# Stage one's up picks over 26 steps, half-width first query weights, and three moves around the transition

## The diff under test

`UP_SPAN` becomes a pair: stage one's 23 up picks are spread over 26 steps (29 before), stage two's stay over 29. The first query weights are rounded by ScalarE and their remainders taken by VectorE in two halves of columns (heads), with the second tile's rounding and remainder between the halves, and the query product waits for one half at a time. ScalarE builds the diagonal of `d_vec` at up step 26 of stage one, not after the up steps. It rounds stage two's third and fourth weight blocks after the branch's first tile, not at up steps 28 and 29, so that the transition's first copy stands ahead of them. In the transition VectorE takes the remainder of the second tile before the statistics of the third.

```diff
 TAIL = 2
+LATE = 4
+DIAG_AT = 26
 NTMP = 5
...
 DOWN_PICKS = [picks + AHEAD for picks in EARLY_PICKS]
-UP_SPAN = 29
+UP_SPAN = (26, 29)
 DVE_ITEMS = list(range(AHEAD_AT + NW, ITEMS))
...
     counts = list(PICKS_IN[s]) + [1] * AHEAD
-    counts += [sum(j * UP_SPAN // left == u for j in range(left)) for u in range(STEPS)]
+    counts += [sum(j * UP_SPAN[s] // left == u for j in range(left)) for u in range(STEPS)]
     assert sum(counts) == PICKS
...
         qk_low = sem("qk_low")
+        first_high = sem("first_high")
         first_low = sem("first_low")
...

-                pool.wait_ge(qk_high, j + 1)
+                pool.wait_ge(qk_high, j)
                 if j < 2:
...

+            def first_weights_high(h):
+
+                act.wait_ge(qk_in[0], 16)
+                cols = slice(h * P, h * P + P)
+                act.copy(wq[:, H, 0, :, cols], wq_raw[:, 0, :, cols]).then_inc(first_high, 1)
+
             def query_weights_high(j):
...

+            def diagonal():
+                act.wait_ge(att_in, 16 * 5)
+                for block in range(SPARE_BLOCKS - DVE_STEP, SPARE_BLOCKS):
+                    act.wait_ge(*hidden_low_done(0, block))
+                for c in range(KC):
+                    ins = act.activation(diag[:, c, :], ident[:], ACT.Copy, scale=dcol[:, c:c + 1])
+                ins.then_inc(diag_done, 1)
+
             x_rounded(0, 0)
-            query_weights_high(0)
+            first_weights_high(0)
             x_rounded(0, 1)
+            first_weights_high(1)
             query_weights_high(1)
...
                         state_matrix(MATRIX_AT.index(u - 1 - NH + LEAD))
-                    if u < STEPS - TAIL and (n := s * ITEMS + STEPS + u + NW) < STAGES * ITEMS:
+                    if s == 0 and u == DIAG_AT:
+                        diagonal()
+                    if u < STEPS - LATE and (n := s * ITEMS + STEPS + u + NW) < STAGES * ITEMS:
                         weights_high(n)
...

-                act.wait_ge(att_in, 16 * 5)
-                for block in range(SPARE_BLOCKS - DVE_STEP, SPARE_BLOCKS):
-                    act.wait_ge(*hidden_low_done(0, block))
-                for c in range(KC):
-                    ins = act.activation(diag[:, c, :], ident[:], ACT.Copy, scale=dcol[:, c:c + 1])
-                ins.then_inc(diag_done, 1)
                 for t in range(NT - 1):
...
                     branch_z(t)
+                    if t == 0:
+                        for i in range(NW - LATE, NW - TAIL):
+                            weights_high((s + 1) * ITEMS + i)
                 branch_x(NT - 1)
...

-            def query_weights_low():
-
-                dve.wait_ge(qk_high, 1)
-                parts = wq[:, :, 0, :, :]
-                dve.tensor_tensor(parts[:, L, :, :], wq_raw[:, 0, :, :], parts[:, H, :, :].bitcast(F32), ALU.subtract).then_inc(first_low, 1)
+            def first_weights_low(h):
+
+                dve.wait_ge(first_high, h + 1)
+                cols = slice(h * P, h * P + P)
+                dve.tensor_tensor(wq[:, L, 0, :, cols], wq_raw[:, 0, :, cols], wq[:, H, 0, :, cols].bitcast(F32),
+                                  ALU.subtract).then_inc(first_low, 1)

...
             x_remainder(0, 0)
-            query_weights_low()
+            first_weights_low(0)
             x_remainder(0, 1)
+            first_weights_low(1)
             statistics_in(2)
...
                 x_remainder(1, 0)
+                x_remainder(1, 1)
                 statistics(1, "ffn", 2)
-                x_remainder(1, 1)
                 branch_sum(3)
...
                 pe.wait_ge(x_low, s * NT + 2 * pair + 2)
-                if s == 0:
-                    pe.wait_ge(qk_low, 1) if h2 else pe.wait_ge(first_low, 1)
+                if s == 0 and h2:
+                    pe.wait_ge(qk_low, 1)
                 for h in heads:
+                    if s == 0 and h2 == 0:
+                        pe.wait_ge(first_low, h + 1)
                     for c in range(KC):
```

## What the kernel has to compute

```python
x = x + 0.5 * ffn(layernorm(x), Wq, keys, e_down, e_up)
x = x + attn(layernorm(x), A_factors, W_b_rank, W_b_state, W_c_rank, W_c_model, D_vec)
x = x + 0.5 * ffn(layernorm(x), Wq, keys, e_down, e_up)

def attn(u, ...):
    state = butterfly(u @ W_b_rank @ W_b_state, A_factors)
    return state @ W_c_rank @ W_c_model + D_vec * u

def ffn(x, Wq, keys, e_down, e_up):          # x: 512 tokens x 512 per core
    q1, q2 = split((x @ Wq).reshape(b, t, 4, 2, 64))
    s1, i1 = top_k(q1 . keys[:, :, 0], 8); s2, i2 = top_k(q2 . keys[:, :, 1], 8)
    scores, pk = top_k(s1[..., :, None] + s2[..., None, :], 8)      # of 64, per head
    index = take(i1 * 128 + i2, pk)                                  # 32 experts of 4096 per token
    hidden = silu(x . e_down[index]) * relu(scores)
    return sum(hidden * e_up[index])
```

## Baseline

| what | before |
| --- | --- |
| time, median of three (us) | 416.46 |
| profiled execution: its own time (us) | 415.53 |
| profiled execution: span of its slowest core (us) | 413.7 |
| TensorE matmul busy | 378.4 us (91%) |
| VectorE busy | 344.7 us (83%) |
| ScalarE busy | 225.7 us (55%) |
| GpSimd busy | 229.1 us (55%) |
| TensorE waiting before 60 us, for the remainders of `xT` | 3.8 us |
| TensorE waiting before the branch's first transpose | 3.1 us |

### Profiler output for the unedited kernel

One profiled execution on the slowest core, in us unless ns is written; L12 is line 12 of the kernel. 1 busy time (PEld: TensorE's weight loads), 2 busy tenths in 40 slices (PEclk: granted clock), 3 DMA queues, 4 the chain that ended last, 5 costly groups with the idle time before them and its releaser, 6 DMA issues.

```text
span 413.7 us, 8569 instructions; the slowest of 8 cores (408.1 to 413.7 us)
## 1 busy us (share of the span) xinstructions
PE 378.4 (91%) x2173; PEld 341.6 (83%) x2173; DVE 344.7 (83%) x843; ACT 225.7 (55%) x573; POOL 229.1 (55%) x242
## 2 busy tenths in 40 slices
PE   6798988999799999899879989999999999889995
PEld 6797978999699778677656989999998997668774
DVE  3679997877666999999976689988776798999996
ACT  2323476686476466556432313778785765546560
POOL 2766553889975878788411100023425258776971
PEclk9899989999899999999999999999999999999999
DMA  7506782775745555455460122636674552454442
GB/s 183 165 1 182 242 246 60 215 238 151 210 142 173 145 158 152 151 172 185 128 204 0 54 102 79 230 120 211 206 215 126 168 164 78 129 158 133 148 135 101
DMA packets 30064, 62.67 MB, mean 151 GB/s; under 512 B 9682, under 2 KB 10322, under 8 KB 30016
## 3 DMA queue, kind: packets, MB, share of 16 engines
q1 hardware_dynamic: 20512, 54.05, 41.5%
q0 software_dynamic: 9504, 8.08, 7.5%
HBM read 79.21 MB, written 9.44 MB: 214 GB/s over the span
## 4 chain that ended last, share of the span: by engine, by line
DVE 28%; PE 26%; issue 21%; ACT 14%; DMA 5%; POOL 4%; DVEq 1%; ACTq 1%; POOLq 0%; SPq 0%
PE B L1031 16%; ACT w L531 6%; DVE rows L861 5%; DVE B L877 5%; DMA raw<-weights 5%; ACT hot L569 4%; PE O L1079 4%; DVE w L907 3%; DVE hid L884 2%; POOL w L411 2%; PE O L1031 2%; DVE i L744 1%; PE O L1166 1%; ACT hval L576 1%; DVE v L735 1%
## 5 line engine op out<-in xcount | busy, mean ns | idle before, releaser
L1031 PE MATMUL O<-w,hs 128*128 128x512 f32 x576 | 135.1, 392 | 8.6 <-DVE hs L890 6.4
L1031 PE MATMUL B<-xT,w 128*128 128x384 f32 x768 | 140.5, 339 | 0.0
L1031 PEld LDWEIGHTS O<-w,hs 128*128 128x128 f32 x576 | 106.9, 188 | 35.5 <-issue 13.7
L1031 PEld LDWEIGHTS B<-xT,w 128*128 128x128 f32 x768 | 133.2, 190 | 0.0
L432 POOL DMA_INDIRECT rows<-experts,idx x64 | 73.9, 1155 | 75.2 <-DVE s L771 37.4
L531 ACT CAST w<-raw 128x512 fp32r<-128x512 f32 x128 | 78.7, 618 | 23.4 <-DMA raw<-weights 20.2
L907 DVE TENSOR_TENSOR w<-raw,w 128x512 fp32r<-128x512 f32 x60 | 64.2, 1070 | 6.0 <-ACT w L531 5.5
L418 POOL TENSOR_TENSOR hs<-hid,hs 128x384 fp32r<-128x384 f32 x56 | 59.1, 1062 | 16.0 <-ACT hs L608 14.1
L411 POOL TENSOR_TENSOR w<-raw,w 128x512 fp32r<-128x512 f32 x36 | 47.3, 1323 | 34.0 <-ACT w L531 33.3
L1079 PE MATMUL O<-hot 128*128 128x128 f32 x384 | 49.6, 285 | 8.2 <-ACT hot L569 8.2
L1079 PEld LDWEIGHTS O<-hot 128*128 128x128 f32 x384 | 47.9, 199 | 10.3 <-issue 10.3
(11 more groups left out here) (100 smaller groups left out, 387.9 us busy)
## 6 DMA issues: line engine op xcount, KB each, us to landing
raw<-weights SPq DMA_DIRECT2D x64, 512.0 KB
lows<-w SPq DMA_DIRECT2D x16, 512.0 KB, 5.7
w<-lows SPq DMA_DIRECT2D x16, 512.0 KB
xres<-x SPq DMA_DIRECT2D x4, 256.0 KB, 5.6
hid<-query_weights SPq DMA_DIRECT2D x2, 512.0 KB, 7.3
rows<-last_expert POOLq DMA_DIRECT2D x2, 512.0 KB
rows<-experts,idx POOLq DMA_INDIRECT x64
y<-xres SPq DMA_DIRECT2D x4, 256.0 KB, 2.1
```

Of the source, the lines that this page charges most:

```text
L1031: ins = pe.matmul(out, lhs(a), rhs(b), start=first and k == 0, stop=last and k == 2)
```

## A guess before measuring

The prediction took the chain that TensorE follows as the bound. Gains of 0.85 (head), 0.6 (accumulator) and 0.5 us (transition) summed to 1.95 us off 416.46 us, so 414.5 us, range 412.8 to 416.0 us.

## Measured

Run time went down by 1.6%.

The changed kernel takes 409.76 us (median of four runs, 408.67 to 410.58) against 416.66 us before (median of four): 0.9837 of the time, 95% interval 0.981 to 0.9865. The prediction was 414.5 us with a range of 412.8 to 416.0 us; the gain is over three times as large.

What follows compares the result with a forecast made beforehand.

Steps and rivals of the forecast that it cites:

- VectorE is full, so closer picks only reorder its queue: Stage one's up steps: VectorE busy 10.00 of 10.00 us, so closer picks only reorder its queue; accumulator ready 0.6 us earlier.
- ScalarE's moves: Diagonal and two roundings moved: no gain by themselves, but ScalarE is kept free for the earlier first copy.
- The head: Before the first query product: halves remove a 0.26 us wait and move about 0.6 us of remainder; start 0.85 us earlier.
- the extra: First query products, 7.47 us: shorter TensorE idle time could give back up to 1.47 us; one chance in five.
- The transition's remainder: Transition: second tile's remainder, 0.69 us, put ahead of another tile's statistics ends about 0.5 us earlier; queries follow.
- The way to the other side: Mid-stage: denser picks delay VectorE's remainders and stall TensorE; 2.5 us lost against 1.35 us gained, about 417.6 us.

## Review

### Why the prediction was wrong

It forecast the right direction (414.5 us, faster) and missed the size: 409.76 us, against 416.66 us before, is below its range of 412.8 to 416.0 us. The main cause of the gain is the closer spacing of stage one's up picks, over 26 steps in place of 29. Alone in the kernel before it gave 412.94 us, 0.9864 of the time (0.9814 to 0.9915); taken out of the changed kernel it left 418.65 us, 1.0023 of the time before, so the rest of the gain hangs on it too. Of the 5.8 us by which the mean span of the eight cores shrank, 3.35 us lie before the evacuation of the accumulator and 1.75 us in the transition behind it.

**The step that failed: "VectorE is full, so closer picks only reorder its queue".** The prediction read 10.00 of 10.00 us busy as work that can't shrink, and gave the accumulator 0.6 us. It was ready 3.35 us earlier after the first up product (68.16 against 71.51 us, mean of eight cores), and 3.17 us earlier with the closer picks alone. Of the 3.35 us, 2.83 us are the two picks no longer behind VectorE's last weight remainder. Behind it each pick is a chain of dot product, SiLU, share and add: from the remainder to the evacuation it is 0.78 us with no pick in between, 3.61 us with two and 8.19 us with four. The other 0.52 us are an earlier remainder (67.38 against 67.90 us), hardly more than two kernels with the same picks differ by (67.90 and 67.45 us).

That the remainder didn't come later, with two more picks ahead of it (2.8 us of VectorE's work: 0.67 us for each dot product, 0.74 us for each add), shows what was wrong with "full": part of the busy time was waiting for GpSimd. In stage one's up steps a remainder takes 0.68 us when no GpSimd subtraction runs beside it. Each longer one (133 on the eight cores before, 150 after) ends 0.55 to 0.56 us behind such a subtraction, and none begins before its rounding is done. What a core's 28 remainders took beyond 0.68 us each came to 13.0 us before, 10.4 us after and 10.5 us with the closer picks alone, so picks fill time that was recorded as busy. The Trainium skill (SBUF — State Buffer, "SBUF: two separate sides") calls the port pair that VectorE and GpSimd share an exclusive lock, on which a VectorE operation with two SBUF inputs and a GpSimd one that reads SBUF block each other for a whole instruction. The trace agrees: a remainder recorded as 2.88 us ends 0.56 us after the second of two GpSimd subtractions. The pace isn't all waiting, either: with two picks fewer ahead of it (a span of 32 steps) the remainder ended 1.7 us earlier.

**The term that was left out: the clock after TensorE's wait in the transition.** The prediction saw the lower clock at the head, gave its return one chance in five, and didn't ask what the 3.06 us of idle time in the transition do. They do the same: six of eight cores needed 19.3 to 20.6 us from the first transpose to stage two's query product, with the granted clock at 0.50 for part of it, the others 17.81 us. Filling this wait with eleven products that nothing reads in the kernel before, and nothing else, gave 17.82 us on all eight cores and 414.48 us, 0.9935 of the time (0.9891 to 0.9979). The closer picks shorten the wait to 0.57 us, and no core falls there any more. Alone, though, they didn't shorten the stretch (19.41 against 19.11 us), as TensorE then waited for ScalarE's copy and the clock fell behind that wait on two cores; with ScalarE's moves and the earlier remainder of the second tile beside them it came to 17.36 us. The prediction was read on core 5, the slowest, which had kept its clock. The Trainium skill (TensorE: Matmul & The Clock Gate, "What's actually happening") has two rates for this gate, half and full; the trace agrees, as core 1's work behind the wait ran at 0.50 before and at 1.00 in the changed kernel.

**The head: right in kind, its size open.** Halves of the query weights were to start the products 0.85 us earlier. They start 0.90 us earlier than in the changed kernel with the weights whole. TensorE idles 2.49 us before them and not 3.37, and the products keep their clock on all eight cores: 6.01 us against 7.27 us. This is the extra that the prediction gave one chance in five, and some luck is in it: with 3.37 us two of eight cores kept the clock before, and in the two other profiles of kernels with halves one and two cores still lost it, one of them after 2.49 us. With the head put back whole the kernel took 411.77 us, 2.0 us more than the changed kernel; the start of the up steps, over all profiles, differs by 0.5 us only, so what reaches the end is open.

**ScalarE's moves: right in kind, but put at nothing in the sum.** They were to gain nothing by themselves but to keep ScalarE free. By themselves they gain nothing: with them kept but the picks at 29 steps the time is 1.0023 of before, since the diagonal then delays the last picks. Beside the closer picks they count: with them undone the branch's first product starts 1.26 us later in the mean, on the slowest core after a wait of 2.91 us for ScalarE's copy, and the time is 0.9891 of before (0.983 to 0.9953) in place of 0.9837.

**The transition's remainder: right.** The second tile's remainder, put ahead of another tile's statistics, was to bring 0.5 us. Where the clock is kept, the stretch from the first transpose to stage two's query product is 17.36 us in the changed kernel and 17.82 us in the kernel before with its wait filled, 0.46 us less; no run changed this alone.

**The way to the other side** (denser picks stall TensorE in mid-stage) didn't come: TensorE's stalls inside the up steps are 2.9 us in the mean after and 3.9 us before, and VectorE's waits for GpSimd shrank.

### What to carry to other kernels

A busy share of 100% isn't proof that an engine is full: compare an operation's shortest and longest records (0.68 and 2.88 us here), and see which other engine's work ends just before the long ones do. In an in-order queue, put chains that pass through other engines among the work that has to wait anyway, and leave none behind the last of it. Where an idle stretch of TensorE ends, read the granted clock behind it on every core, as the wait may be paid a second time, and the slowest core of one profile need not show it.

### What was not expected of the hardware

TensorE's idle 3.1 us in the transition left six of eight cores at a granted clock of 0.50 and two at 1.00, in one execution of one program; with 4.15 us idle (picks back at 29 steps in the changed kernel) all eight fell, and with 0.5 to 1.0 us (the changed kernel) none did. At the head, 2.49 us of idle time was followed by the full clock on all eight cores of the changed kernel, but on seven of eight with its picks back at 29 steps.

Eleven useless products in a wait brought a kernel to 0.9935 of its time (0.9891 to 0.9979) without any other engine's work being moved.
